# Four slots for tanh and difference, and the output bias summed in PSUM, in a fused attention and FFN kernel on 8 cores

## The edit

`th` and `d` get four slots, one for each quarter of a unit, so that ACT and GpSimd wait for `v_mix` of the unit before only, and GpSimd forms all four differences in step 4. The bias leaves GpSimd: DVE splits it once into three bf16 rows (at partitions 0, 32 and 64 of `bo3`), and every output product begins with a product of a matrix of ones with `bo3` in the same bank. The four products of `r` follow the query product in step 2. In the FFN, `v_half1`, `v_norm` and the store of the result are spread over the chunks, one row group every seven chunks and no longer every chunk, the load of `yb` is issued after the seventh ring load instead of the fourth, and `t_yT` waits for its own quarter. `junk` shares the space of `slab8`.

```diff
-        [("r", 0, -1), ("r", 1, -1), ("q", 3, 1), ("r", 2, -1), ("r", 3, -1), ("rkv", 0, 0)],
+        [("q", 3, 1), ("r", 0, -1), ("r", 1, -1), ("r", 2, -1), ("r", 3, -1), ("rkv", 0, 0)],
...
-        ("hr", 2048, BF16), ("d", 1024, F32), ("th", 1024, BF16), ("latoT", 512, BF16),
+        ("hr", 2048, BF16), ("d", 2048, F32), ("th", 2048, BF16), ("latoT", 512, BF16),
...
-                if m == 3 and i >= 1:
+                if m == 6 and i >= 1:
                     s_res(e, i - 1)
...
         if u == 0:
             e.wait_ge(sm["w_o"], 16)
+            e.wait_ge(sm["v_bo"], 1)
+        e.matmul(pf(bk), A("ones"), A("bo3")[:, h * 512:(h + 1) * 512], start=True, stop=False)
         e.wait_ge(sm["v_mix"], 4 * u + 4)
         for c in range(8):
             mm = e.matmul(pf(bk), A("mixT")[:, c * 256 + g * 128:c * 256 + (g + 1) * 128],
                           A("wo")[:, c * 1024 + h * 512:c * 1024 + (h + 1) * 512],
-                          start=(c == 0), stop=(c == 7))
+                          start=False, stop=(c == 7))
...
         if i >= 3:
-            e.wait_ge(sm["v_e1"], QG * (i - 3) + QG)
+            e.wait_ge(sm["v_e1"], QG * (i - 3) + t + 1)
...
     def v_mix(e, u, i):
-        d = A("d")[:, (i % 2) * 512:(i % 2 + 1) * 512]
+        d = A("d")[:, i * 512:(i + 1) * 512]
...
+    def v_bo(e):
+
+        e.memset(A("ones"), 1.0)
+        e.memset(A("bo3"), 0.0)
+        rest = A("bo")
+        for n in range(3):
+            part = A("th")[:, n % 2 * 1024:(n % 2 + 1) * 1024]
+            e.tensor_copy(part, rest)
+            e.drain()
+            op = e.tensor_copy(sb["bo3"].ap()[32 * n:32 * n + 1, :],
+                               sb["th"].ap()[32 * n:32 * n + 1, n % 2 * 1024:(n % 2 + 1) * 1024])
+            if n < 2:
+                left = A("d")[:, n * 1024:(n + 1) * 1024]
+                e.tensor_tensor(left, rest, part, ALU.subtract)
+                e.drain()
+                rest = left
+        op.then_inc(sm["v_bo"], 1)
...
         e.wait_ge(sm["t_o"], 4 * u + i + 1)
-        e.wait_ge(sm["g_xb"], 2 * u + g + 1)
+        e.wait_ge(sm["res_ld%d" % g], (u + 1) * 16)
...
+                if v == 0 and j == 1:
+                    v_bo(e)
...
-            if i >= 2 and c < QG:
-                v_half1(e, i - 2, c, bank_s(i - 1))
-            if i >= 2 and 2 <= c < 2 + QG:
-                v_norm(e, i - 2, c - 2)
+            if i >= 2 and c % 7 == 0 and c // 7 < QG:
+                v_half1(e, i - 2, c // 7, bank_s(i - 1))
+            if i >= 2 and c % 7 == 2 and c // 7 < QG:
+                v_norm(e, i - 2, c // 7)
...
     def a_th(e, u, i):
         e.wait_ge(sm["t_g"], 4 * u + i + 1)
-        if 4 * u + i >= 2:
-            e.wait_ge(sm["v_mix"], 4 * u + i - 1)
+        if u >= 1:
+            e.wait_ge(sm["v_mix"], 4 * (u - 1) + i + 1)
...
-            if i >= 2 and 3 <= c < 3 + QG:
-                a_out_store(e, i - 2, c - 3)
+            if i >= 2 and c % 7 == 4 and c // 7 < QG:
+                a_out_store(e, i - 2, c // 7)
...
-    def g_bias(e, u, g):
-        y = A("res")[:, g * 1024:(g + 1) * 1024]
-        e.wait_ge(sm["res_ld%d" % g], (u + 1) * 16)
-        e.tensor_tensor(y, y, A("bo"), ALU.add).then_inc(sm["g_xb"], 1)
-
     def g_diff(e, u, i):
         e.wait_ge(sm["a_lt"], 2 * u + 2)
         e.wait_ge(sm["v_r"], 4 * u + i + 1)
-        if 4 * u + i >= 2:
-            e.wait_ge(sm["v_mix"], 4 * u + i - 1)
+        if u >= 1:
+            e.wait_ge(sm["v_mix"], 4 * (u - 1) + i + 1)
...
-                if j == 3 and old:
-                    g_bias(e, v - 1, 0)
-                    g_bias(e, v - 1, 1)
                 if j == 4 and old:
-                    g_diff(e, v - 1, 0)
-                    g_diff(e, v - 1, 1)
-                if j == 5 and old:
-                    g_diff(e, v - 1, 2)
-                    g_diff(e, v - 1, 3)
+                    for i in range(4):
+                        g_diff(e, v - 1, i)
```

More of the change, by code:

```diff
@@ L185 @@
     "t_sc v_max a_exp t_tr a_pt g_sel t_pv v_nrm t_lt a_lt "
-    "t_ls v_lsub a_lexp v_lp g_lp t_at a_at t_lpv a_lpv t_r v_r t_g a_th g_d v_mix t_o g_xb v_y1 "
+    "t_ls v_lsub a_lexp v_lp g_lp t_at a_at t_lpv a_lpv t_r v_r t_g a_th g_d v_mix v_bo t_o v_y1 "
     "ring0 ring1 ring2 ring3 y1_ld0 y1_ld1 y1_ld2 y1_ld3 y1n_st0 y1n_st1 y1n_st2 y1n_st3 res_ld "
@@ L235, in build_program @@
         ("newer", 128, U8), ("latmask", 1024, BF16), ("valid", 2, F32), ("bcols", 28, F32),
-        ("bv", 1024, F32), ("bo", 1024, F32), ("brv", 256, F32), ("acc", NCH, F32),
+        ("bv", 1024, F32), ("bo", 1024, F32), ("bo3", 1024, BF16), ("ones", 128, BF16), ("brv", 256, F32), ("acc", NCH, F32),
         ("nmax", 8, F32), ("rr", 8, F32), ("lst", 24, F32), ("msum", 8, F32),
-        ("slab", 4096, F32), ("slab8", 4096, FP8), ("junk", 1024, BF16)])
+        ("slab", 4096, F32), ("slab8", 4096, FP8)])
     place(base, [
@@ L245, in build_program @@
         ("ors", 4, F32)])
+    sb["junk"] = nc.alloc_sbuf_tensor_at("junk", [128, 1024], BF16, offset=where["slab8"])
     sb["stage"] = nc.alloc_sbuf_tensor_at("stage", [128, 8192], F32, offset=where["P"])
@@ L667, in tensor_attention @@
                 if j == 2:
-                    if old:
-                        t_r(e, v - 1, 0)
-                        t_r(e, v - 1, 1)
                     if new:
@@ L673, in tensor_attention @@
                     if old:
-                        t_r(e, v - 1, 2)
-                        t_r(e, v - 1, 3)
+                        for i in range(4):
+                            t_r(e, v - 1, i)
                     if now:
@@ L984, in v_mix @@
     def v_mix(e, u, i):
-        d = A("d")[:, (i % 2) * 512:(i % 2 + 1) * 512]
+        d = A("d")[:, i * 512:(i + 1) * 512]
         e.wait_ge(sm["g_d"], 4 * u + i + 1)
         e.wait_ge(sm["a_th"], 4 * u + i + 1)
-        e.scalar_tensor_tensor(d, A("th")[:, (i % 2) * 512:(i % 2 + 1) * 512], 1.0, d, ALU.add,
+        e.scalar_tensor_tensor(d, A("th")[:, i * 512:(i + 1) * 512], 1.0, d, ALU.add,
                                ALU.mult)
@@ L1381, in a_th @@
         e.wait_ge(sm["t_g"], 4 * u + i + 1)
-        if 4 * u + i >= 2:
-            e.wait_ge(sm["v_mix"], 4 * u + i - 1)
-        e.activation(A("th")[:, (i % 2) * 512:(i % 2 + 1) * 512], pf(fill_bank("g", i, u)),
+        if u >= 1:
+            e.wait_ge(sm["v_mix"], 4 * (u - 1) + i + 1)
+        e.activation(A("th")[:, i * 512:(i + 1) * 512], pf(fill_bank("g", i, u)),
                      AF.Tanh).then_inc(sm["a_th"], 1)
@@ L1526, in g_diff @@
         e.wait_ge(sm["v_r"], 4 * u + i + 1)
-        if 4 * u + i >= 2:
-            e.wait_ge(sm["v_mix"], 4 * u + i - 1)
-        e.tensor_tensor(A("d")[:, (i % 2) * 512:(i % 2 + 1) * 512],
+        if u >= 1:
+            e.wait_ge(sm["v_mix"], 4 * (u - 1) + i + 1)
+        e.tensor_tensor(A("d")[:, i * 512:(i + 1) * 512],
                         A("localT")[:, i * 512:(i + 1) * 512], A("hr")[:, i * 512:(i + 1) * 512],
```

## The program it belongs to

```python
def attn(x):                                   # L0_attn_ref, cut
    q, k, v = split(x @ qkv_w + qkv_b)         # 16 heads of 64
    local = softmax_window(q, k, v, window=128)
    pooled = x.reshape(B, 64, 32, D).mean(axis=2)
    rk, rv = split(pooled @ rkv_w + rkv_b)
    lat_out = softmax(mask(rq(x) @ rk.T / 8)) @ rv
    remote = lat_out @ rout_w + rout_b
    gate = sigmoid(local @ gl_w + remote @ gr_w)
    mixed = gate * local + (1.0 - gate) * remote
    return mixed @ out_w + out_b

def ffn(x):                                    # activations and weights quantized
    return bitlinear(silu(bitlinear(x, w_gate)) * bitlinear(x, w_up), w_down)

x = layernorm(x + attn(x))
x = layernorm(x + ffn(x))
```

## Where the time went without the edit

| what | value |
|---|---|
| median of 3 runs | 2430.12 us (2428.44 to 2701.0) |
| profiled execution, its own time | 2428.52 us |
| its span, slowest core | 2427.0 us |
| spans of the eight cores | 2411.2 to 2427.0 us |
| mean granted clock of the cores | 0.954 to 0.960 |
| PE busy | 2141.1 us (88%) |
| DVE busy | 1682.8 us (69%) |
| ACT busy | 761.1 us (31%) |
| POOL busy | 516.0 us (21%) |
| first gate product of the FFN (L748) starts | 1011.2 us |

### Its profile

One profiled execution on the slowest core, in us unless ns is written; L12 is line 12 of the kernel. 1 busy time (PEld: TensorE's weight loads), 2 busy tenths in 40 slices (PEclk: granted clock), 3 DMA queues, 4 the chain that ended last, 5 costly groups with the idle time before them and its releaser, 6 DMA issues.

```text
span 2427.0 us, 42353 instructions; the slowest of 8 cores (2411.2 to 2427.0 us)
## 1 busy us (share of the span) xinstructions
PE 2141.1 (88%) x13410; PEld 1147.3 (47%) x13410; DVE 1682.8 (69%) x2852; ACT 761.1 (31%) x1474; POOL 516.0 (21%) x608
## 2 busy tenths in 40 slices
PE   3788887988898864398999999999999999999997
PEld 2456655655666532144444444444444444444443
DVE  3678787887877774466886766776766767728764
ACT  1467665666666651121210210211201201201100
POOL 0133334665656662000001001000000000000001
PEclk9899999999999986699999999999999999999998
DMA  9866664456666542422333423423333432222322
GB/s 287 216 198 213 198 214 146 143 182 182 182 188 187 188 135 94 145 92 105 130 137 116 157 87 122 149 99 118 139 105 104 156 105 105 104 72 106 119 70 104
DMA packets 91686, 345.77 MB, mean 142 GB/s; under 512 B 10704, under 2 KB 23376, under 8 KB 77136
## 3 DMA queue, kind: packets, MB, share of 16 engines
q1 hardware_dynamic: 63504, 285.83, 35.4%
q10 hardware_dynamic: 23040, 46.15, 5.0%
q0 software_dynamic: 4928, 11.08, 3.0%
HBM read 291.18 MB, written 62.91 MB: 146 GB/s over the span
## 4 chain that ended last, share of the span: by engine, by line
PE 65%; DVE 9%; DMA 8%; issue 6%; DVEq 5%; ACT 4%; POOL 2%; SPq 1%; ACTq 1%; POOLq 0%
PE ps L748 30%; PE ps L797 18%; PE ps L624 5%; PE ps L451 4%; DMA slab<-tff 3%; PE ps L462 2%; DMA y1d<-res 2%; DVE d L988 1%; ACT P L1342 1%; DVEq L1262 1%; DMA res<-xin 1%; DVEq L990 1%; DVEq L866 1%; DVE mx L1201 1%; POOL d L1529 1%
## 5 line engine op out<-in xcount | busy, mean ns | idle before, releaser
L748 PE MATMUL ps<-xqT,ring 128*128 128x512 bf16 x4096 | 905.5, 383 | 22.2 <-DVE inner L1179 20.8
L748 PEld LDWEIGHTS ps<-xqT,ring 128*128 128x128 fp8e4 x4096 | 402.3, 99 | 511.5 <-issue 46.4
L1478 ACT ACTIVATE sg<-ps,mcols 128x512 f32<-128x512 f32 x256 | 175.9, 687 | 1084.9 <-PE ps L748 999.4
L797 PE MATMUL ps<-ring,q 128*128 128x512 fp8e4 x2048 | 445.4, 379 | 1.8 <-ACT xqT L1460 1.8
L1179 DVE TENSOR_TENSOR inner<-sg,ps 128x512 f32<-128x512 f32 x256 | 174.9, 683 | 207.4 <-PE ps L748 206.4
L797 PEld LDWEIGHTS ps<-ring,q 128*128 128x128 bf16 x2048 | 200.0, 98 | 241.7 <-issue 4.6
L1205 DVE TENSOR_REDUCE pm<-inner 128x512 f32<-128x2048 f32 x56 | 206.4, 3685 | 2.8 <-DVE inner L1179 2.4
L1342 ACT ACTIVATE P<-ps,nmax 128x128 bf16<-128x128 f32 x512 | 146.3, 375 | 142.1 <-DVE nmax L867 142.1
L1599 POOL TENSOR_TENSOR yrs<-ymv,cols 128x1 f32<-128x1 f32 x32 | 7.0, 219 | 857.2 <-DVE ymv L1105 857.2
L1154 DVE TENSOR_TENSOR qt<-inner,sxbc 128x512 f32<-128x512 f32 x256 | 174.9, 684 | 3.8
L451 PE MATMUL ps<-xhT,wk 128*128 128x256 bf16 x1024 | 131.1, 288 | 47.5 <-ACT th L1384 42.1
(11 more groups left out here) (143 smaller groups left out, 2515.7 us busy)
## 6 DMA issues: line engine op xcount, KB each, us to landing
slab<-tff SPq DMA_DIRECT2D x192, 512.0 KB, 5.3
ring<-tape SPq DMA_DIRECT2D x96, 1024.0 KB, 4.8
res<-xin SPq DMA_DIRECT2D x32, 512.0 KB, 5.7
y1d<-res SPq DMA_DIRECT2D x32, 512.0 KB, 6.3
ys<-y1d SPq DMA_DIRECT2D x32, 512.0 KB, 7.3
y1nd<-ys ACTq DMA_DIRECT2D x32, 512.0 KB, 2.7
yb<-y1nd SPq DMA_DIRECT2D x32, 512.0 KB, 7.2
yout<-yb ACTq DMA_DIRECT2D x32, 512.0 KB, 2.7
```

The costliest lines, as they stand in the source:

```text
L748: mm = e.matmul(pf(bs + og % 4), seg[:, ((og % 8) * 8 + k) * 128:((og % 8) * 8 + k + 1) * 128], A("xqT")[:, (i % 2) * 4096 + k * 512:(i % ...
L797: mm = e.matmul(pf(bk + t), A("q2")[:, kk * 512 + t * 128:kk * 512 + (t + 1) * 128], seg[:, (kk % 16) * 512:(kk % 16 + 1) * 512], start=(k ...
L1478: e.activation(A("sg")[:, (c % 2) * 512:(c % 2 + 1) * 512], pf(bank_s(i) + (2 * c) % 4), AF.Silu, scale=A("mcols")[:, 0:1]).then_inc(sm["a ...
```

## A guess before measuring

TensorE was taken to bound both stages. The terms 38 + 28 - 10 + 15 - 13.8 - 3 were summed to 54 us less, giving 2376 us, range 2342 to 2410.

## On the chip

The edit saved 1.7% of the run time.

The changed kernel takes 0.9827 of the time before (95% interval 0.9805 to 0.9849), about 42 us less; its profiled execution took 2387.58 us, where that of the kernel before took 2428.52 us. (The median over four of its executions reads 2507.47 us only because two of them fell in a state in which one die has a lower clock; the ratio leaves them out.)

The account below looks back on a forecast made before the run.

Parts of the forecast that it names:

- gain of over 2%: Whole kernel: faster by over 2%, chance 0.56; within 2% had 0.41, slower by over 2% had 0.03.
- The tanh wait: Attention, TensorE fills waiting for tanh to leave a bank: four slots free tanh from the mix, 38 of 42.1 us less.
- The scores' wait for the exponential: Attention: earlier differences from GpSimd let DVE's mix and maxima come sooner; half of the wait, 28 us, goes.
- 10 us set aside: Attention: some idle time only moves to the step from scores over maximum to exponential; 10 us taken off the gain.
- The FFN, forecast at 15 us: FFN: spreading the finish of old rows takes 15 of the 20.8 us the gate product waited for DVE.
- The added products: Attention, TensorE: 64 bias products of 512 columns add 13.8 us, sixteen taking 3.45 us.
- The split of the bias: DVE: some 7 us of work done once, of which 3 us were counted as added time.

## Review

### Why the prediction was nearly right in time, and where its steps missed

The time forecast was 2376 us, 54 us less; measured were about 42 us less, a ratio of 0.9827 (0.9805 to 0.9849), and so the gain of over 2% that was held the likeliest (0.56) did not come. The main cause of the outcome is that DVE's queue holds TensorE up less in two places: in the FFN the gate product waited 7.8 us for DVE's `inner` instead of 20.8 us, and in attention the scores waited 33.7 us for the exponential, behind DVE's maximum, instead of 57.3 us. In the FFN, spreading the finish of old rows over the chunks, with a later load of `yb` and with each transpose waiting for its own quarter only, took, alone, 22.6 us off (ratio 0.9907, 0.9879 to 0.9936). In attention, four slots alone took 21 us off and the bias off GpSimd alone 14 us, and the new order of the latent branch's output products (`r`) in step 2 gave 10 to 14 us of it back. Each of these comes from a run with that part alone, or with that part alone put back.

- **The tanh wait, forecast to fall by 38 of 42.1 us: this step failed.** It fell by 8.4 us, to 33.7 us. The prediction read two rows as one fact, that TensorE waits for tanh and that tanh waits for the mix. But ACT waited for the mix ahead of the third and fourth tanh, and TensorE waits for the bank of the first, which ACT reaches behind the exponential of the step and the latent exponential: 2.50 us of waiting in the timeline before, 2.25 us after. Before, 34.6 of the 42.1 us stood ahead of products that waited for the first tanh of a unit and 7.5 us ahead of those that waited for the third. With four slots alone ACT's wait for the mix went from 59.2 us to nothing, and TensorE's wait for tanh still was 33.9 us; with the bias off GpSimd alone, and two slots left, it was 35.2 us. No run moved the first tanh in ACT's order.
- **The scores' wait for the exponential, forecast to fall by 28 of 57.3 us: right in mechanism, a little large.** It fell by 23.6 us, to 33.7 us. DVE waited 7.5 us for GpSimd's difference between 400 and 960 us instead of 40.0 us, so the maxima queued behind the mix come sooner. Part of the way there was not forecast: ACT's copy `PT` stood behind the tanhs that waited for the mix (and a weight slab), and GpSimd's selection and its third and fourth difference stood behind `PT` (before, `PT` began at 644.27 us, 3.5 us after its input was there; after, the like copy began 0.15 us after its input). Both the slots and the bias off GpSimd shorten the wait: alone, the slots cut it to 39.4 us of 57.3 us (43.4 of 58.1 us as a mean of the eight cores), and the bias to 47.8 us; the bias took 25.4 us off DVE's wait for the difference (40.0 to 14.6 us), of which 12.9 us came back as waiting for tanh.
- **10 us set aside for idle time that moves to the step over maximum and exponential: near in size by luck, wrong in place.** The new order put the fourth `r` product (of the latent branch) into the bank of a query product issued just ahead of it, whose reader stands behind the exponential on ACT. TensorE waits 21.4 us there, where 10.0 us stood before. With the old order and all else of the change the kernel took 2377.48 us, ratio 0.9769 (0.9755 to 0.9783).
- **The FFN, forecast at 15 us: mis-sized, and measured at 22.** The wait term was right: 20.8 us fell to 7.8 us. Left out was the clock. Each of six tiles had a stall of 2.9 to 3.3 us near its start, and behind it the granted clock was low: 0.58 in the 4 us after a stall of 2.91 us, with 10 products issued for 20. In each of the six tiles the stretches of 8 us around it lose 1.6 to 1.7 us by the granted clock, 10 us in all; after the change no such stretch in these tiles falls below 0.97. 13.0 us of waiting and 10 us of clock make 23 us, against 22.4 us measured from the first gate product to the last. The busy time of the same 4096 products agrees: 905.5 us before, 895.6 us after. That the clock at 1.2 or 2.4 GHz follows how busy the engine has been of late is also what the Trainium skill states, "TensorE: Matmul & The Clock Gate", section "What's actually happening"; the trace agrees, 0.58 behind the long stall and 1.00 behind one of 1.14 us.
- **The added products, counted at 13.8 us: too dear, size open.** Without them the full change was faster by 3 us by the first gate product, and by 9 us by the ratios (0.979 against 0.9827). The two were measured in different series. Without the products TensorE waited more, 38.1 us instead of 35.4 us for the exponential and 22.8 us instead of 20.7 us for the query copy (means of eight cores), and its granted clock was lower, 0.9605 instead of 0.9632 in the profiled executions. So part of the products' 13.8 us stood where TensorE would have waited or run slower; how the rest divides was not shown.
- **The split of the bias, counted at 3 us:** its instructions lie between 81 and 88 us of the trace, in the first unit; what it costs was not measured apart.

The errors partly cancelled: the forecast counted 30 us too much for tanh and 4 us too much for the scores, against 7 us of gain too little in the FFN and 5 to 11 us of cost too much for the products. That leaves 16 to 22 us too much, where 12 us are missing between forecast and measurement; the rest was not traced.

### What to carry to other kernels

A wait of TensorE on an engine and a wait of that engine on a third are one chain only if they stand before the same instruction: look in the timeline which of the unit's four tanh each belongs to. Where fills take PSUM banks in turn, a change of their order changes which reader each waits for; here, moving one product two places cost 10 to 14 us. And a stall of about 3 us on a dense TensorE stage should be charged with the slow stretch behind it (here 1.7 us more), so work that can slip on DVE is spread between its long reductions. The wait of one engine may also be paid by what stands behind it in that engine's order: ACT's wait before the third tanh seems to have cost TensorE more through the copy behind it than through the tanh (alone, the four slots took 15 us off the scores' wait as a mean of the cores, and 9 us off the wait for tanh).

### What the runs showed of the hardware

- The granted clock fell behind a single stall of about 3 us in an otherwise dense stretch (0.58 in the next 4 us), and did not fall behind stalls of 0.8 to 1.2 us (1.00 behind one of 1.14 us).
- GpSimd's difference, 128x512 in bf16 to f32, took 1162 ns before and 1375 ns when all four follow each other beside DVE's mix. With four slots alone it took 1365 ns, with the bias off GpSimd alone 1166 ns, so the longer time goes with the four in a row. The work did not change, only what ran beside it. That the two engines contend in SBUF was not tested by a run of its own.

```profile
L1529 POOL TENSOR_TENSOR d<-localT,hr 128x512 f32<-128x512 bf16 x44 | 50.2, 1162 | 2.4 <-DVE mixT L991 2.4
```

- With 64 more products in attention the mean granted clock of the eight cores was higher, 0.9632 against 0.9605 without them.
